# Expert tiles of the far tokens inside the third attention pass, and the first bias added by ScalarE from PSUM

**Profile.** The page is one execution under the profiler, slowest core; times in us unless marked ns, Lnnn a source line. Parts: engine busy times, 40 slices in busy tenths (PEclk is TensorE's granted clock), DMA queues, the critical chain, the costliest instruction groups (busy, mean ns, idle before and its releaser), DMA issues.

```text
span 544.7 us, 8658 instructions
## 1 busy us (share of the span) xinstructions
PE 357.5 (66%) x2164; PEld 252.7 (46%) x2165; DVE 330.0 (61%) x974; ACT 181.2 (33%) x376; POOL 193.2 (35%) x341
## 2 busy tenths in 40 slices
PE   0743689756998166899689999991066260089890
PEld 0532233532433132433579999991036150078880
DVE  7787788668600969600676656565469887037680
ACT  1012046410454010554145545445450550034440
POOL 9010000577899700377030000276600006614541
PEclk9975569855799655899779999996578555579996
DMA  2898000000000000011112222232190001233320
GB/s 65 221 371 307 1 0 0 3 0 0 2 0 0 0 0 0 16 53 53 35 54 79 62 63 67 69 95 67 45 340 8 0 1 59 97 80 77 96 53 0
DMA packets 36217, 34.55 MB, mean 63 GB/s; under 512 B 6259, under 2 KB 26949, under 8 KB 36192
## 3 DMA queue, kind: packets, MB, share of 16 engines
q1 hardware_dynamic: 32432, 26.83, 15.8%
q0 software_dynamic: 3712, 7.44, 4.8%
q10 hardware_dynamic: 48, 0.00, 0.0%
HBM read 19.92 MB, written 14.79 MB: 64 GB/s over the span
## 4 chain that ended last, share of the span: by engine, by line
PE 47%; DVE 25%; issue 9%; DMA 7%; POOL 5%; ACT 3%; DVEq 1%; SPq 0%; ACTq 0%; POOLq 0%
PE ps L886 13%; PE ps L1001 10%; PE ps L1012 8%; DVE mx L1488 4%; PE ps L860 4%; DMA y<-back,posu 4%; PE ps L827 3%; PE ps L875 3%; POOL rows L460 3%; DMA wide<-back,posu 2%; DVE stats L1133 1%; PE ps L991 1%; DVE rs_a L1127 1%; DVE rs_a L1126 1%; DVE wide L1698 1%
## 5 line engine op out<-in xcount | busy, mean ns | idle before, releaser
L460 POOL DMA_INDIRECT rows<-token_rows,posu x48 | 48.3, 1006 | 131.6 <-DVE token_rows L1443 60.2
L1612 DVE TENSOR_TENSOR hb<-ps,b_in 128x512 f32<-128x512 f32 x69 | 47.6, 689 | 66.9 <-PE ps L1001 54.7
L1001 PE MATMUL ps<-xsT,w_now 128*128 128x128 f32 x552 | 79.3, 290 | 6.9 <-issue 2.7
L1001 PEld LDWEIGHTS ps<-xsT,w_now 128*128 128x128 f32 x552 | 71.0, 202 | 12.2 <-issue 4.6
L1012 PE MATMUL ps<-w_out,hg 128*128 x552 | 74.5, 280 | 1.5 <-ACT hg L679 1.2
L886 PE MATMUL ps<-wide,v_now 128*32 128x309 f32 (+2 forms) x256 | 71.5, 420 | 2.9 <-ACT wmod L604 1.7
L1012 PEld LDWEIGHTS ps<-w_out,hg 128*128 128x128 f32 x552 | 68.5, 196 | 1.8 <-issue 1.7
L679 ACT ACTIVATE hg<-hb 128x512 f32<-128x512 f32 x69 | 43.4, 630 | 49.5 <-DVE hb L1612 49.4
L1488 DVE TENSOR_REDUCE mx<-ps 128x512 f32 (+2 forms) x48 | 43.7, 949 | 11.9 <-PE ps L860 11.9
L860 PE MATMUL ps<-feat,qs 128*128 x128 | 38.3, 435 | 13.9 <-DVE mx L1488 9.4
L827 PE MATMUL ps<-identb,stack 128*128 128x128 bf16 x152 | 17.4, 311 | 41.5 <-DVE stack L1323 16.2
(11 more groups left out here) (335 smaller groups left out, 587.0 us busy)
## 6 DMA issues: line engine op xcount, KB each, us to landing
rows<-zeros SPq DMA_DIRECT2D x22, 256.0 KB, 6.6
xs<-rows SPq DMA_DIRECT2D x69, 64.0 KB, 1.8
back<-ys SPq DMA_DIRECT2D x46, 64.0 KB, 1.6
w_in<-in_L_ffn_w_fc SPq DMA_DIRECT2D x1, 2048.0 KB, 14.2
w_in<-in_L_ffn_W SPq DMA_DIRECT2D x1, 2048.0 KB, 8.9
rest<-rows SPq DMA_DIRECT2D x23, 65.0 KB, 1.9
token_rows<-in_L_attn_x SPq DMA_DIRECT2D x1, 832.0 KB, 8.2
wmod<-in_L_wmod SPq DMA_DIRECT2D x2, 384.0 KB, 4.1
```

Source lines behind the costliest of these rows:

```text
L460: pool.indirect_dma_start(ROWS[l], bass.IndirectOffsetOnAxis(ap=posu[:, k, j:j + 1], axis=0), token_rows[:, j, 0:WIDTH[l]], None).then_inc ...
L1001: mm = pe.matmul(ps[:, c % RING, n * P:(n + 1) * P], w_now[:, c % 2, n * P:(n + 1) * P], xsT[:, c % 2, :], start=True, stop=True)
L1612: v.tensor_tensor(hb[:, c % 2, :].rearrange("p (b t) -> p b t", b=NB), ps[:, c % RING, :].rearrange("p (b t) -> p b t", b=NB), b_in[:, l, ...
```

**Starting point.**

| what | before |
|---|---|
| time, median of 3 | 546.73 us |
| the profiled execution: time, span | 546.46 us, 544.7 us |
| busy: TensorE, VectorE, ScalarE, GpSimd | 357.5, 330.0, 181.2, 193.2 us |
| mean granted TensorE clock | 0.779 |
| third pass: transposes of its stack begin, last matmul of its weighing ends | 193.4 us, 260.3 us |
| first indirect gather of layer 0 begins, last one has landed | 348.5 us, 394.0 us |
| one ScalarE ACTIVATE from PSUM: 128x128, 128x512 | 0.44 us, 0.76 us |
| four ScalarE ACTIVATEs of 128x128 from SBUF in a row | 1.63 us |
| scatter of rows, issue to landing, median | 2.2 us |

**Reference program.**

```python
x = x + ga * L0_attn(modulated_norm(x))      # 16 heads of 8, three passes:
#   windows 256, then up to 281, then up to 309 tokens; only these change;
#   qcur = qcur + iter_out; the window follows mean(|iter_out - prev|)
h = modulated_norm(x)
probs = softmax(h @ router_w.T); topk_probs, topk_idx = top_k(probs, 2)   # then normalised
hid = gelu_new(einsum('nc,ech->neh', h, w_fc) + b_fc)      # 8 experts, 128 -> 512
out = einsum('neh,ehc->nec', hid, w_proj) + b_proj         # 512 -> 128
x = x + gb * einsum('nec,ne->nc', out, combine)
x = x + ga * L1_attn(modulated_norm(x))      # complex decay over all tokens, 32 frequencies
h = modulated_norm(x)                        # top-1 of 8 experts, relu, gate = its probability
x = x + gb * L1_ffn(h)
```

**Modification.** The far router is computed within the first pass (in turns of three tiles), and the far rows are placed before the second. The 26 far scatters are issued one after another, each behind the landing of the one before, with the last three doublings of the rotation tables between the first of them. Tiles 0 to 2 run in the gap behind the second pass, tile 3 ahead of the third pass's scores, tiles 4 to 11 one per pair of heads within them, tiles 12 and 13 ahead of its weighing, and the other 32 behind it, among the near router's steps. The score stage of the third pass, the tiles' transposes and the tiles' outputs have one set of PSUM banks each where they had two. The expert's first weights are loaded by a DMA for each tile. A row carries the number of its place, and its result is scattered there directly; a plain load brings the results back in token order.

```diff
+GAP1 = 3
+S_FIRST = 4
+S_LAST = S_FIRST + HEADS // 2
+GAP2 = S_LAST + 2
+ROUTE = 7
...
 # SyncE
+                def load_w(k, c, e):
+                    t = RING * k + c
+                    if not isinstance(t, int) or t >= RING:
+                        sp.wait_ge(sem("h_ready"), t - (RING - 1) + tiles_before(l))
+                    sp.dma_start(w_now[:, c % RING, :], w_fc[:, bass.ds(e, 1), :].rearrange("c e h -> c (e h)")).then_inc(
+                        sem(f"w_loaded{c % RING}"), 16)
+                def load_back(q):
+                    lo, hi = ARRIVAL[q]
+                    for k, y in enumerate((y0, y1)):
+                        sp.dma_start(y[:, lo:hi, :], back[k * N + lo * P:k * N + hi * P, :].rearrange("(j p) c -> p j c", p=P)
+                                     ).then_inc(sem(f"back_loaded{q}"), 16)
...
 # GpSimd
-            scatter_rows("far", 0)
-            scatter_rows("near", 0)
-            gather_rows("far")
-            gather_rows("near")
-            scatter_rows("all", 1)
+            for m in range(NPOW - 3):
+                double(m)
+            ready_to_scatter("far", 0)
+            sent = 0
+            for k in range(2):
+                if k:
+                    set_places(NA, NT, N)
+                    pool.wait_ge(sem("places_set"), 3)
+                for j in range(NA, NT):
+                    scatter_row("far", 0, k, j)
+                    sent += 1
+                    if k == 0 and j - NA < 3:
+                        double(NPOW - 3 + j - NA)
+                    pool.wait_ge(sem("scattered_far"), 16 * sent)
+            for t in range(NEAR_AT):
+                send_tile(0, t)
...
+            def send_tile(l, t):
+                r = t % RING
+                pool.wait_ge(sem("ys_ready"), t + 1 + tiles_before(l))
+                where, rows_ = ((back, 2 * N), (out_rows, N))[l]
+                pool.indirect_dma_start(where, bass.IndirectOffsetOnAxis(ap=target[r], axis=0),
+                                        ys[:, r, :], None, bounds_check=rows_ - 1, oob_is_err=False
+                                        ).then_inc(sem(f"ys_sent{r}"), 16)
...
 # ScalarE
-                    act.activation(hg[:, c % RING, :], hb[:, c % 2, :], fn).then_inc(sem("hg_ready"), 1)
+                for n in range(NB):
+                    ins = act.activation(hg[:, c % RING, n * P:(n + 1) * P], ps[:, H_BANK + c % 2, n * P:(n + 1) * P],
+                                         (ACT.Gelu_apprx_tanh, ACT.Relu)[l], bias=b_in[:, l, bass.ds(e, 1), n])
+                ins.then_inc(sem("hg_ready"), 1)
...
 # TensorE: scores of the third pass
+                def pair(i, banks):
+                    for b in range(2):
+                        pe.wait_ge(sem("max_free"), 2 * i + (HEADS * it + b + (1 if banks == 2 else 2)))
+                        for j in range(nj):
+                            mm = pe.matmul(ps[:, 3 * (b % banks) + j, 0:nw], qs[:, bass.ds(i, 1), j * P:(j + 1) * P],
+                                           ks[:, bass.ds(2 * i + b, 1), 0:nw], start=True, stop=True)
+                        mm.then_inc(sem("s_ready"), 1)
+                if it < 2:
+                    with pe.Fori(0, HEADS // 2) as i:
+                        pair(i, 2)
+                else:
+                    with pe.Fori(0, HEADS // 8) as i:
+                        e = ids(RING * i + (S_FIRST - 2), RING)
+                        for c in range(RING):
+                            pair(RING * i + c, 1)
+                            tile(0, i, S_FIRST + c, e[c])
...
 # TensorE: the order
+            scores(0)
             attend(0)
-            router0("far")
+            turn_att(0)
+            count("far")
+            pe.wait_ge(sem("counts_read"), 1)
+            next_queries(0)
+            scores(1)
             attend(1)
-            count("far")
+            pe.wait_ge(sem("experts_placed"), 1)
+            pe.wait_ge(sem(f"ld_experts0"), 32)
+            pe.wait_ge(sem("out_gated"), 3)
+            turn_x(0, 0, 0)
+            turn_x(0, 0, 1)
+            tiles(0, 0, 1)
+            turn_att(1)
+            tiles(0, 1, 2)
+            next_queries(1)
+            tiles(0, 2, GAP1)
+            scores(2)
+            tiles(0, S_LAST, S_LAST + 1)
             attend(2)
...
```

More of the change, by code:

```diff
@@ L78 @@
 RING = 4
+GAP1 = 3
[3 more added lines that the diff above has]
+ROUTE = 7
+FAR_HEAD = 7
+NEAR_ROUNDS = (T0 - 2 - TFAR) // RING
+NEAR_LAST = TFAR + RING * NEAR_ROUNDS
+NEAR_AT = GAP2 + ROUTE
+FAR_TURNS = [(a, min(a + 3, NT)) for a in range(NA, NT, 3)]
+ROW0 = D + 2
+ROW1 = 2 * ROW0
 REST = D + 2
-ROW1 = D + REST
+IDX, GATE = D, 2 * D + 1
+NOWHERE = 1 << 20
 SLOT = 8
@@ L95 @@
 SA, CA, GA, SB, CB, GB = range(6)
+NPOW = N.bit_length()
 TWO_PI = 2 * np.pi
@@ L264, in build_adaln @@
         NTILE = {0: T0, 1: T1}
+        ROWS = {0: rows0, 1: rows1}
         NTH = {"far": 1, "near": 2, "all": 3}
-        ROWS = {0: rows0, 1: rows1}
-        TURN_BANK = {"far": 0, "near": 3}
+        COUNT_AT = {"far": (6, P, 6, 2 * P), "near": (0, 0, 1, 0), "all": (3, 0, 4, 0)}
+        LOGITS_AT = {"far": (7, 3 * P), "near": (2, 0), "all": (2, 0)}
+        H_BANK, XT_BANK, Y_BANK = 3, 5, 6
+        STACK_BANK = (0, 1, 2, 7)
         def tiles_before(l):
@@ L389, in sorted_tiles @@
                     rounds(1, whole)
-                for t in range(RING * whole, T + RING * (1 - l)):
+                left = range(RING * whole + 2, T)
+                e = ids(left[0], len(left))
+                for t in range(RING * whole, T):
                     if t + RING < T:
                         step(0, t)
-                    finish(0, t - RING)
+                    if t + 2 < T:
+                        load_w(0, t + 2, e[t + 2 - left[0]])
+                    next_rest(0, t - RING)
+                    if l == 0 and t == TFAR + RING:
+                        wait_sent(TFAR)
+                        for q in range(len(CHUNKS["far"])):
+                            load_back(q)
+                if l == 0:
+                    sp.wait_ge(sem("ys_ready"), T0)
+                    load_experts(sp, 1)
+                    wait_sent(T0)
+                    load_back(len(CHUNKS["far"]))
             sorted_tiles(0)
[L397 to L401, removed]
             sorted_tiles(1)
@@ L497, in _ @@
             pool.wait_ge(sem("sines"), 1)
[L499 to L509, removed]
@@ new lines, in _ @@
+            for t in range(NEAR_AT):
+                send_tile(0, t)
+            ready_to_scatter("near", 0)
+            for k in range(2):
+                for j in range(NA):
+                    scatter_row("near", 0, k, j)
+                if k == 0:
+                    send_tile(0, NEAR_AT)
+                    pool.wait_ge(sem("scattered_near"), 16 * NA)
+                    set_places(0, NA, N)
+                    pool.wait_ge(sem("places_set"), 4)
+            for t in range(NEAR_AT + 1, T0):
+                send_tile(0, t)
@@ L552, in _ @@
+            pool.wait_ge(sem("scattered_near"), 16 * NA * 2)
+            set_places(0, NT, 0)
+            pool.wait_ge(sem("places_set"), 5)
+            ready_to_scatter("all", 1)
+            for j in range(NT):
+                scatter_row("all", 1, 0, j)
+            for t in range(T1):
+                send_tile(1, t)
             for r in range(RING):
-                pool.wait_ge(sem(f"ys_sent{r}"), 16 * len(range(r, T1, RING)))
+                pool.wait_ge(sem(f"ys_sent{r}"), 16 * (len(range(r, T0, RING)) + len(range(r, T1, RING))))
@@ L607, in softmax_exp @@
                     head(0, q)
-                with act.Fori(0, HEADS // 4 - 1) as i:
-                    head(i + 1, 0)
-                    take(i)
-                    for q in range(1, 4):
-                        head(i + 1, q)
+                if it == 0:
+                    for i in range(HEADS // 4 - 1):
+                        head(i + 1, 0)
+                        router_far(4 * i + 4)
+                        take(i)
+                        for q in range(1, 4):
+                            head(i + 1, q)
+                            router_far(4 * i + q + 4)
+                else:
+                    with act.Fori(0, HEADS // 4 - 1) as i:
+                        head(i + 1, 0)
+                        take(i)
+                        for q in range(1, 4):
+                            head(i + 1, q)
                 take(HEADS // 4 - 1)
@@ L707, in _, with ids @@
-            experts(0)
+                act.wait_ge(sem("xs_used"), t + 1 + tiles_before(l))
+                if not isinstance(t, int) or t >= 2:
+                    act.wait_ge(sem("h_ready"), t - 1 + tiles_before(l))
+                act.activation(xsT[:, c % 2, :], ps[:, XT_BANK, 0:P], ACT.Identity, scale=sc, bias=bi
+                               ).then_inc(sem("xsT_ready"), 1)
+            regs = [act.alloc_register(f"act_expert_{c}") for c in range(RING)]
+            def ids(first, n):
```

(205 more changed lines are left out.)

713 lines of the change are left out of this document (306 added, 407 removed).

**Forecast.** It took TensorE to bound the expert tiles (2.16 us each) and VectorE the third pass's scores. Terms -34 - 13 + 21 + 10 + 8 + 15 + 2 = +9 us; leaning a little under, it predicted 553 us, range 530 to 574.

**Effect.** Change in run time: +10.9%.

The changed kernel takes 606.30 us (median of 9 runs, 602.8 to 608.86) against 546.53 us in the runs of the kernel before beside it: a ratio of 1.1093, 95% interval 1.106 to 1.1126, so 11% slower. Its profiled execution took 606.23 us, its span is 604.5 us.

The account below looks back on a forecast made before the run.

Parts of the forecast that it names:

- The tile loop: 32 tiles behind the third pass, 69 us plus 10 us of near router's VectorE work: 79 instead of about 113 us, -34.
- Layer 1: ScalarE's four short activations for one, some 0.4 us each, stay just under TensorE's pace: +2 us over all.
- The early part: Far logits inside the first pass and placing before the second: +8 us.
- The stall before the first tile: Far scatters and rotation doublings end near 197 us; tiles stand before the attention output's turning, stalling TensorE near 15 us.
- the mixed scores: Third pass: with one set of banks, a pair of heads with its tile takes 5.4 us at best; +21 us for eight.
- gap tiles: Tiles run in the gaps: +10 us.
- The return: After the last tiles, scattering results straight to token order leaves one landing, one load and the gating, about 8 us: -13.

**Why the prediction was right about the direction and wrong about the size.**

The main cause of the 60 us is waiting, in two places: the change put GpSimd's scatters and doublings on TensorE's path, and it starved the tile loops, so that taking 14 of 46 tiles out of layer 0's loop shortened it by 2.2 us only. Letting the far scatters go without waiting for each other and setting the doublings behind them gave back 23.7 us, the largest single piece. Bringing the far results back behind the last tile, and not between the last tiles, gave 11.9 us, and second PSUM banks for the tiles' transposes and outputs 6.2 us (of this, 3 us stand ahead of every tile that got them, for a reason not known). With these, a later load of the row numbers and the scores apart from the tiles, the kernel took 561.7 us, which gives back 44.6 us of the 60.

That the forecast had the direction right is in part luck. It set costs of 56 us against savings of 47 us, and with a few terms a little off it would have come out the other way; measured were costs of 73 us and savings of 13 us.

- **The tile loop, forecast at -34 us, came to -2.2 us. This is the step that failed.** The forecast took 2.16 us for each of the 32 tiles left behind the third pass and added 10 us for the near router's VectorE work. In the trace an undisturbed tile takes 1.90 us, so the pace was not too hopeful; but the loop took 107.4 us for the 79 forecast (and 109.6 us before, where the forecast counted 113). TensorE waits for VectorE to empty the one output bank (3.56, 2.57 and 3.21 us at layer norm, placing and additions), and for weights, once for 5.40 us behind eight return loads. With the far returns behind the tiles the loop was some 14 us shorter, about half of what was missed. The forecast had the returns only behind the tiles, though the change puts those of the far rows between the last tiles.
- **Resident weights are no remedy.** With the first weights resident and copied by VectorE the kernel took 621.5 us, 15 us more: the waits ahead of a tile's first matmuls fell from 11.9 to 3.7 us, and those for VectorE rose from 13.0 to 19.3 us.
- **Layer 1, forecast within a +2 us for both layers, came to +9.9 us.** The same pipeline runs there without other work between its tiles. Second banks alone took 3.2 us off it and the row numbers' load one tile later alone 0.5 us; in the kernel with both it takes 67.5 us, where the kernel before has 66.8. So these two limits hide each other: with one taken away the other stays. The forecast looked only at ScalarE for the pace, and that was the wrong engine: its four steps take 1.14 us together, beside 0.46 us for the modulation.
- **The early part, forecast at +8 us, came to +19.7 us.** Placing between the passes was in the sum; that the doublings would run beside VectorE's chain and lengthen it was not. That cost some 6.0 us: the second pass began at 125.9 us with the doublings moved, and at 131.9 to 132.0 us in five kernels with them in place. Some 4.8 us were lost ahead of the first pass's scores, where the angles of the recurrence are now computed, and 5.1 us inside the first pass, where the far router stands.
- **The stall before the first tile came out right, in part by luck**: 15 us forecast, 16.0 us found, and with the free scatters it vanished. The scatter cost and the order were right (2.6 us a piece forecast, 2.55 us found). But the chain of scatters ended at 209.6 us and not near 197, and the second pass ended at 195.6 us and not near 184; the two errors cancelled.
- **The third pass was right in size, with one price wrong**: +21 us for the mixed scores and +10 us for gap tiles, against 23.6 + 4.2 us. Three score matmuls mostly took 0.57 us between tiles, not 0.97 us, and a pair of heads with its tile took 4.9 us on average, not 5.4. With scores and tiles apart the kernel took 610.9 us, 4.6 us more, so mixing them is no loss.
- **The return was right in number, -13 us forecast and -11.1 us found, but not for free**: the short end is bought in the tile loop. With the far returns behind the tiles TensorE waited 17.3 us for the returned rows, and the kernel was still 11.9 us faster.

The sum was +9 us and the forecast 553 us, with a range up to 574 us. Of the 53 us between forecast and result, 32 us are the loop, 12 us the early part and 8 us layer 1.

Open: some 15 us between the kernel with the five edits and the one before. Its loop still takes 87.9 us for 32 tiles, with waits of 3.56 and 2.51 us for VectorE and one of 3.95 us ahead of a tile's first matmuls. The near router's VectorE work and the near scatters still stand in it, and the second banks begin only behind the first two of these waits; no run took them out. Why VectorE's copy in place of the loads made it slower was only read from longer waits in its trace, not isolated.

**What to carry to other kernels.**

When tiles of a pipeline are spread among other work, cost each foreign piece by the wait it causes: a piece that is longer than the pipeline's slack (here one output bank, at a pace of 1.90 us a tile) stops TensorE, and the matmuls behind the stop often run slow. A term for such a loop is not the tiles' pace times their number. Look in the diff for what else enters the queue that feeds the tiles, and for waits inside a loop of DMAs; a chain of 26 scatters of 2.55 us is 66 us on whatever comes to need it. And move a piece of work only when the place that it leaves can close up: here 14 tiles left a loop that was then bound by waits.

**What the runs showed of the hardware.**

GpSimd's elementwise work lengthens some of VectorE's: the cast from fp32 to bf16 of 128x384 in SBUF took 1.79 us beside a doubling and 0.36 us without. A tensor_tensor with an operand in PSUM (128x384) stayed at 0.56 us. The Trainium skill, GPSIMD Engine Reference, section Specifications, says that GpSimd shares its SBUF interfaces with VectorE and contends with two-port modes and with instructions of two SBUF inputs. The trace agrees that VectorE is slowed; in which mode the cast ran it does not show. Of the instructions with two SBUF inputs, the 128x384 ones beside a doubling stayed at 0.56 to 0.63 us, while one of 128x48 took 1.15 us for 0.21.

ScalarE's four 128x128 activations from PSUM with a per-partition bias took 1.14 us together, 0.285 us each in a row, where the modulation's single one, also from PSUM, takes 0.46 us. They replaced an addition of 0.69 us on VectorE and one activation of 0.63 us.

The same three score matmuls took 0.97 us in the kernel before, in a stretch whose granted clock is 0.50, and 0.57 us mixed with tiles, in a stretch with 0.87 over all. After idle times of 3.56 and 5.40 us, eight fp32 matmuls took 2.07 and 2.05 us at a granted clock of 0.51 and 0.50; after one of 1.02 us they took 1.15 us. After 3.21 us the first eight took 1.15 us, at a granted clock of 1.00, and the next eight 1.87 us, at 0.51.
